# Cross attention of a decoder layer: row places ahead of the layernorm on VectorE, normalisation on ScalarE, and the expert plan in the same block

**Profile.** How to read it: one execution, slowest core, us unless ns; L and a number is a source line. 1 busy time by engine, 2 the same in 40 slices (tenths; PEclk the granted TensorE clock), 3 DMA queues, 4 the chain that set the end, 5 groups by cost and what they waited for, 6 DMA issues and landing times. The chain is left out here.

```text
span 1276.8 us, 29453 instructions
## 1 busy us (share of the span) xinstructions
PE 1069.5 (84%) x9255; PEld 769.2 (60%) x9255; DVE 813.0 (64%) x2193; ACT 697.3 (55%) x1271; POOL 642.6 (50%) x833
## 2 busy tenths in 40 slices
PE   3899999999999999676566542079999999999977
PEld 1355555555555555454343322079999999999933
DVE  1778778777777787166555554256666656566648
ACT  1778888888888885443333321045555555555500
POOL 1756666666666664015555555424444444444434
PEclk9899999999999999596768765589999999999989
DMA  2101010101101000111111111111111111111157
GB/s 69 34 10 34 10 34 8 33 11 38 33 8 33 0 1 2 33 34 59 51 50 42 34 34 34 46 47 49 48 46 47 47 44 48 44 49 44 39 169 230
DMA packets 76950, 55.09 MB, mean 43 GB/s; under 512 B 11206, under 2 KB 71760, under 8 KB 76896
## 3 DMA queue, kind: packets, MB, share of 16 engines
q1 hardware_dynamic: 56704, 33.13, 9.3%
q0 software_dynamic: 8416, 16.93, 4.0%
q10 hardware_dynamic: 11776, 4.36, 1.3%
HBM read 32.68 MB, written 22.16 MB: 43 GB/s over the span
## 5 line engine op out<-in xcount | busy, mean ns | idle before, releaser
L538 DVE SCALAR_TENSOR_TENSOR near<-ps,c_cw,near 128x512 f32<-128x512 f32 x256 | 177.3, 743 | 33.4 <-ACT near L444 32.8
L1478 DVE TENSOR_TENSOR f_hidden<-ps,f_silu 128x512 f32<-128x512 f32 x135 | 93.4, 692 | 128.2 <-ACT f_silu L1453 111.9
L857 POOL DMA_INDIRECT rows<-row,to x128 | 124.0, 969 | 59.0 <-issue 58.4
L1385 POOL DMA_INDIRECT results<-f_y,f_place x135 | 134.8, 998 | 33.7 <-POOL f_gate L1383 20.0
L1409 PE MATMUL ps<-f_xT,f_w 128*128 128x128 f32 x1080 | 143.7, 276 | 0.0
L1414 PE MATMUL ps<-f_xT,f_w 128*128 128x128 f32 x1080 | 143.5, 276 | 0.0
L1423 PE MATMUL ps<-f_w,f_hidden 128*128 128x128 f32 x1080 | 142.7, 275 | 0.0
L305 PE MATMUL ps<-near,qT 128*64 128x512 f32 x512 | 137.8, 616 | 5.8 <-POOL far L197 5.8
L197 POOL TENSOR_TENSOR near<-kpad,c_cw 128x1024 f32<-128x1024 f32 x64 | 121.4, 1917 | 38.7 <-ACT kpad L425 38.7
L1448 ACT COPY f_w<-w_all 128x512 f32 x135 | 83.6, 619 | 98.7 <-PE ps L1423 97.0
L305 PE MATMUL ps<-far,qT 128*64 128x512 f32 x512 | 132.6, 596 | 0.0
(11 more groups left out here) (200 smaller groups left out, 1857.3 us busy)
## 6 DMA issues: line engine op xcount, KB each, us to landing
f_row<-rows SPq DMA_DIRECT2D x135, 65.0 KB, 1.8
c_parts<-results SPq DMA_DIRECT2D x16, 512.0 KB, 4.6
staged<-in_L_ffn_w SPq DMA_DIRECT2D x24, 256.0 KB, 4.2
x_in<-in_x SPq DMA_DIRECT2D x16, 256.0 KB, 2.9
ctx_in<-in_ctx SPq DMA_DIRECT2D x16, 256.0 KB, 2.9
out<-c_done ACTq DMA_DIRECT2D x16, 256.0 KB, 3.8
results<-f_y,f_place POOLq DMA_INDIRECT x135, 2.3
rows<-row,to POOLq DMA_INDIRECT x128, 2.3
```

The source lines that it names most:

```text
L538: last = nc.vector.scalar_tensor_tensor(out=near[half][:, :, j, :], in0=ps_k, scalar=consts["cw"][:, o, 1:2], in1=near[half][:, :, j, :], ...
L857: pool.indirect_dma_start(rows, bass.IndirectOffsetOnAxis(to[p][:, t, n:n + 1], 0), row[p][:, t, n, :], None).then_inc(scattered, 16)
L1385: pool.indirect_dma_start(results, bass.IndirectOffsetOnAxis(place[s][:, 0:1], 0), y[s][:], None, bounds_check=last_place, oob_is_err=Fals ...
L1478: nc.vector.tensor_tensor(hidden[p][:], ps_3[p], silu[p][:], ALU.mult).then_inc(hidden_done, 1)
```

**Starting point.**

| | us |
|---|---|
| median of 3 runs (range) | 1277.85 (1277.18 to 1278.32) |
| the profiled execution's own time | 1278.51 |
| its span in the trace | 1276.8 |
| busy over the span: PE, VectorE, ScalarE, GpSimd | 1069.5, 813.0, 697.3, 642.6 |
| busy from 577 to 820 us: PE, VectorE, ScalarE, GpSimd | 117.2, 127.2, 69.1, 143.4 |
| granted TensorE clock from 577 to 820 us, share of full | 0.66 |
| the 128 scatter issues of line 857: start of the first and of the last | 577.2, 818.2 |
| residual's start of the units before any scatter (line 1109) | 550.50, 559.31, 569.79 |
| in a steady unit: rank read to row places (lines 1187 to 1193) | 622.17 to 623.00 |
| in a steady unit: residual to aggregated moments (lines 1109 to 1118) | 629.75 to 631.79 |

**Reference program.**

```python
x = layernorm(x + self_attention(x))
x = layernorm(x + cross_attention(x, ctx))        # scores, softmax, values; no heads
scores = x @ gate_w.T                             # 8192 tokens, 8 experts, top 2 by sparse mixer
for e in range(8):
    w_tok = mult1 * (idx[:, 0] == e) + mult2 * (idx[:, 1] == e)
    h = silu(x @ w1[e].T) * (x @ w3[e].T)
    out = out + w_tok[:, None] * (h @ w2[e].T)
x = layernorm(x + out)
```

**Change tried.** VectorE makes mixer weights and row places ahead of the layernorm's statistics and writes the places straight into the index tile that the scatter reads, so GpSimd's copy of them and the drain behind it fall away; an instruction of one element stands ahead of the scatters in their place. VectorE adds eps and negates the mean, GpSimd makes the power and the product of both, and ScalarE normalises with scale and bias. Residual and moments get two buffers. The ranks move from bank 7 to bank 0 of PSUM, with other waits. The semaphore of the scatters becomes one for each of two buffers. The plan's instructions move to the end of the cross-attention block, and that block waits for all scatters at its end; the plan's arithmetic is the same under other tile names.

```diff
-        ps_r = ps[:, 7, 448:480].rearrange("p (t e) -> p t e", t=TG)
+        ps_r = ps[:, 0, 448:480].rearrange("p (t e) -> p t e", t=TG)
...
         @block.gpsimd
-            def rsqrt(w):
-                pool.wait_ge(mv_done, w + 1)
-                nc.gpsimd.tensor_tensor(veps[:], mv[:, :, 1], consts["eps"][:, 0:mv.shape[1]], ALU.add).then_inc(veps_done, 1)
+            def moments_to_line(w, p):
                 pool.wait_ge(veps_done, w + 1)
-                nc.gpsimd.tensor_tensor(rstd[:], veps[:], consts["mhalf"][:, 0:TG], ALU.pow).then_inc(rstd_done, 1)
+                need(pool, x2_done, w - 1)
+                nc.gpsimd.tensor_tensor(rstd[p][:], veps[p][:], consts["mhalf"][:, 0:TG], ALU.pow).then_inc(rstd_done, 1)
+                pool.wait_ge(rstd_done, w + 1)
+                nc.gpsimd.tensor_tensor(bias[p][:], minus[p][:], rstd[p][:], ALU.mult).then_inc(bias_done, 1)
 
             def scatter(w, p):
+                need(pool, opened, w)
                 pool.wait_ge(row_x, 2 * w + 2)
                 pool.wait_ge(row_id, w + 1)
                 pool.wait_ge(weight_done, w + 1)
-                pool.wait_ge(offset_done, w + 1)
-                need(pool, scattered, 128 * (w - 1))
-                nc.gpsimd.tensor_tensor(to[p][:], target[:], zeros[:], ALU.add).then_inc(to_done, 1)
-                pool.drain()
+                pool.wait_ge(to_done, w + 1)
+                nc.gpsimd.tensor_tensor(gate_p[0:1, :], nought[0:1, :], nought[0:1, :], ALU.add).then_inc(opened, 1)
                 for t in range(TG):
                     for n in range(TOP):
                         pool.indirect_dma_start(rows, bass.IndirectOffsetOnAxis(to[p][:, t, n:n + 1], 0),
-                                                row[p][:, t, n, :], None).then_inc(scattered, 16)
+                                                row[p][:, t, n, :], None).then_inc(scattered[p], 16)
...
             skewed(pool, UNITS, LAG, START, body)
+            for p in range(2):
+                pool.wait_ge(scattered[p], 64 * UNITS)
...
         @block.tensor
             def x_transposes(u, p):
                 need(pe, x1T_sb, u)
+                need(pe, rank_read, u - 5)
...
             def p_transposes(w, p):
-                need(pe, rank_read, w - 2)
...
             def ranks(w):
                 pe.wait_ge(both_done, w + 1)
-                pe.wait_ge(res_done, upto(w + 3, UNITS))
+                pe.wait_ge(x1T_sb, upto(w + 6, UNITS))
...
         @block.scalar
+            def layernorm_apply(w, p):
+                act.wait_ge(bias_done, w + 1)
+                need(act, x2t_mm, w - 1)
+                need(act, x2_kept, w - 1)
+                for t in range(TG):
+                    last = nc.scalar.activation(x2[p][:, t, :], res[p][:, t, :], ACT.Identity,
+                                                bias=bias[p][:, t:t + 1], scale=rstd[p][:, t:t + 1])
+                last.then_inc(x2_done, 1)
...
                 if (w := stage(i, 3, UNITS)) is not None:
+                    layernorm_apply(w, 1 - p)
                     keep_x2(w, 1 - p)
...
         @block.vector
-            def layernorm_apply(w, p):
-                dve.wait_ge(rstd_done, w + 1)
-                need(dve, x2t_mm, w - 1)
-                need(dve, x2_kept, w - 1)
-                for t in range(TG):
-                    last = nc.vector.tensor_scalar(x2[p][:, t, :], res[:, t, :], mv[:, t, 0:1], rstd[:, t:t + 1],
-                                                   ALU.subtract, ALU.mult)
-                last.then_inc(x2_done, 1)
+            def moments_out(w, p):
+                dve.wait_ge(mv_done, w + 1)
+                nc.vector.tensor_scalar(veps[p][:], mv[:, :, 1], EPS, None, ALU.add)
+                nc.vector.tensor_scalar(minus[p][:], mv[:, :, 0], -1.0, None, ALU.mult).then_inc(veps_done, 1)
...
-                nc.vector.tensor_tensor(target[:], region[:], offset[:], ALU.add).then_inc(offset_done, 1)
+                need(dve, scattered[p], 64 * (w - p))
+                nc.vector.tensor_tensor(to[p][:], region[:], offset[:], ALU.add).then_inc(to_done, 1)
...
                 if (u := stage(i, 1, UNITS)) is not None:
                     bias_v(u, 1 - p)
+                if (w := stage(i, 5, UNITS)) is not None:
+                    mixer_weights(w, 1 - p)
+                    row_places(w, 1 - p)
                 if (w := stage(i, 3, UNITS)) is not None:
-                    layernorm_stats(w)
+                    layernorm_stats(w, 1 - p)
                 if (w := stage(i, 4, UNITS)) is not None:
                     copy_gate(w)
+                if (w := stage(i, 3, UNITS)) is not None:
+                    moments_out(w, 1 - p)
                 if (w := stage(i, 2, UNITS)) is not None:
                     normalise(w, p)
-                if (w := stage(i, 3, UNITS)) is not None:
-                    layernorm_apply(w, 1 - p)
-                if (w := stage(i, 5, UNITS)) is not None:
-                    mixer_weights(w, 1 - p)
-                    row_places(w)
 
             skewed(dve, UNITS, LAG, START, body)
+            dve.drain()
+            nc.vector.tensor_copy(last_b[:], carried[:]).then_inc(counted, 1)
             nc.vector.tensor_scalar(limits[:], consts["numbers"][:, 0:MT], float(WT), None, ALU.mult)
             dve.wait_ge(count_mm, 1)
...
-        cross_attention(nc, ps, consts, dram, x_all, rows, carried)
-        plan_tiles(nc, ps, consts, rows, carried, tile_row, tile_weights)
+        cross_attention(nc, ps, consts, dram, x_all, rows, carried, tile_row, tile_weights)
```

More of the change, by code:

```diff
@@ L733, in _, with cross_attention @@
             nc.tensor.matmul(ps[:, 4, 0:P], bv_wide[:], consts["woT"][:], start=True, stop=True).then_inc(bias_mm, 1)
-def cross_attention(nc, ps, consts, dram, x_all, rows, carried):
+def cross_attention(nc, ps, consts, dram, x_all, rows, carried, tile_row, tile_weights):
     TG = 4
@@ L767, in cross_attention @@
         inverse = tile("xinverse", [P, TG])
-        res = tile("xres", [P, TG, D])
+        res = [tile(f"xres{p}", [P, TG, D]) for p in range(2)]
         stats = tile("xstats", [P, TG, 6])
         mv = tile("xmv", [P, TG, 2])
-        veps = tile("xveps", [P, TG])
-        rstd = tile("xrstd", [P, TG])
+        veps = [tile(f"xveps{p}", [P, TG]) for p in range(2)]
+        minus = [tile(f"xminus{p}", [P, TG]) for p in range(2)]
+        rstd = [tile(f"xrstd{p}", [P, TG]) for p in range(2)]
+        bias = [tile(f"xbias{p}", [P, TG]) for p in range(2)]
         x2 = [tile(f"x2_{p}", [P, TG, D]) for p in range(2)]
@@ L794, in cross_attention @@
         offset = tile("offset", [P, TG, TOP])
-        target = tile("target", [P, TG, TOP], U32)
-        zeros = tile("xzeros", [P, TG, TOP], U32)
         to = [tile(f"to{p}", [P, TG, TOP], U32) for p in range(2)]
         row = [tile(f"row{p}", [P, TG, TOP, RW]) for p in range(2)]
+        nought, gate_p = tile("xnought", [P, 1]), tile("xgate", [P, 1])
         ps_xt, ps_ct, ps_q, ps_k, ps_v = (ps[:, n, :] for n in range(5))
@@ L813, in cross_attention @@
         pt_mm, pt_sb, o_mm, res_done = (sem(n) for n in ("pt_mm", "pt_sb", "o_mm", "res_done"))
-        mv_done, veps_done, rstd_done = (sem(n) for n in ("mv_done", "veps_done", "rstd_done"))
+        mv_done, veps_done, rstd_done, bias_done = (sem(n) for n in ("mv_done", "veps_done", "rstd_done", "bias_done"))
         x2_done, x2t_mm, x2T_sb, gate_mm, gate_sb = (
             sem(n) for n in ("x2_done", "x2t_mm", "x2T_sb", "gate_mm", "gate_sb"))
-        x2_kept, zeroed = sem("x2_kept"), sem("zeroed")
+        x2_kept = sem("x2_kept")
@@ L818, in cross_attention @@
         r_step, gap_done, powers_done, weight_done = sem("r_step"), sem("gap"), sem("powers"), sem("weight")
-        both_done, rank_mm, to_done, row_x, row_id = sem("both"), sem("rank_mm"), sem("to"), sem("row_x"), sem("row_id")
-        scattered, rank_read, offset_done = sem("scattered"), sem("rank_read"), sem("offset")
+        both_done, rank_mm, row_x, row_id = sem("both"), sem("rank_mm"), sem("row_x"), sem("row_id")
+        rank_read, to_done = sem("rank_read"), sem("to")
+        scattered = [sem(f"scattered{p}") for p in range(2)]
@@ L822, in cross_attention @@
+        opened = sem("opened")
         ctx_tiles = dram["ctx_1024"].rearrange("(t b) s e -> (b s) t e", b=BT)
+        MT = B * S // WT
+        last_b = tile("t_carried_b", [P, E], BF16)
+        row_count = tile("t_count", [P, E])
+        pad_at = tile("t_pad_at", [P, E], I32)
+        more_rows = tile("t_more", [P, E, MT])
+        limits = tile("t_limits", [P, MT])
+        tiles = tile("t_tiles", [P, E])
+        upto_e = tile("t_upto_e", [P, E, E])
+        ends = tile("t_ends", [P, E])
@@ new lines, in cross_attention @@
+        tile_base = tile("t_base", [P, E])
+        past = tile("t_past", [P, NT, E])
+        tile_expert = tile("t_expert", [P, NT])
+        is_e = tile("t_is_e", [P, NT, E])
+        based = tile("t_based", [P, NT, E])
```

(96 more changed lines are left out.)

**Predicted.** It took a new circle (normalisation, ScalarE's queue, gate, ranks, places, statistics, power) to bound a full unit at 13.9 us, ahead of GpSimd's 12. Units 34 and plan 12: 1277.85 - 34 - 12 = 1232 us, range 1212 to 1249.

**Outcome.** New time over old: 0.9601, so faster.

The kernel after takes 1227.69 us, median of 4 runs (1226.2 to 1228.79), beside 1278.09 us for the kernel before on the same chip: a ratio of 0.9601, with a 95% interval of 0.9589 to 0.9613. That is 50.4 us less. The span of its profile is 1227.0 us, and the experts' block begins at 783.32 us instead of 834.01, 50.7 us earlier: the whole difference lies ahead of it.

The account below looks back on a forecast made before the run.

Parts of the forecast that it names:

- 34 us in the units of cross attention: Cross-attention units: eleven full units gain 24 us, the last four about 4 each, the first lose some; 34 us net.
- 12 us from the plan: End of cross attention: the plan runs under the last unit's scatters, 12.9 us less, of which perhaps 1 returns.
- The mechanism: Cross attention: places ahead of statistics and normalisation on ScalarE let a scatter issue right behind power and product.
- its case for a slower kernel: Cross attention: new circle, VectorE waiting for ranks ahead of statistics, takes 17.5 us a unit; 1287 us, chance slower 0.02.
- eleven units with products: Full cross-attention units: each gains 2.2 us, eleven of them 24 us.
- The new circle: Full cross-attention unit: normalise, ScalarE's queue, transposed copy, gate, ranks, places, statistics, power end later than GpSimd; 13.9 us.
- Normalisation to last rank product: Stretch of the new circle: 10.6 us in the trace, less the exponent's 1.92 us wait for VectorE, becomes 8.7 us.
- GpSimd's own need: GpSimd alone in a cross-attention unit: 1.04 + 0.3 + 0.2 + 0.3 + 10.1 = about 12 us.
- the last four units: Cross-attention units with few products left: gain about 4 us each, down to GpSimd's own 12.
- the first units, before any scatter: Cross-attention units that ran at 10.5 us before any scatter: lose some of the gain, leaving 34 us net.

**Why the prediction was right, and where it was off.**

The forecast was 1232 us, 46 less than before, from two terms: 34 us in the units of cross attention and 12 us from the plan.

**The main cause.** Before, each unit went once round a circle: GpSimd's power, VectorE's normalisation behind it, the row places behind that, then GpSimd's eight scatters, which stood in front of the next power. It took 16.0 us a unit; in one of them VectorE waited 4.0 us for the power and GpSimd 3.2 for the places. The change cuts it. With everything else of the change kept and only the two cuts undone (VectorE normalises, places last) the kernel took 1252.8 us, 25.1 above the kernel after; with the index copy and drain put back as well 1268.5 us, another 15.7. The remaining 9.5 us to the 1278.0 of before are about what the plan costs when it alone is put back into its own block, 9.6 us.

**The mechanism held, its two halves did not add up as the prediction had them.** The prediction gave the gain to the new order and to ScalarE's normalisation together. Either is enough: with the order alone the kernel took 1228.5 us, with ScalarE's normalisation alone 1218.2, with both 1227.7. So the second half does not help, and where ScalarE normalises, the new order costs 9.5 us. The prediction had named this cost only as its case for a slower kernel, the ranks' wait ahead of the statistics at 17.5 us a unit. It is there, and much smaller: VectorE does weights and places for 1.9 us (625.22 to 627.16) ahead of the statistics and the gate copy, and TensorE waits 3.4 us a unit for that copy, where with the places last it waits 1.5 for it and 1.4 for the rank read. That is 0.5 of the 0.7 us a unit that the kernel with the places last gains over the eleven units with products.

**The new circle was the right one, and its parts were sized well for the first units.** The prediction had the next circle go from ScalarE's normalisation through its queue and the transposed copy to the gate and the ranks on TensorE, then to VectorE's places and statistics and back to the power. Forecast 13.9 us for a full unit, measured 13.6 in the four units from 617.36 us on. Normalisation to last rank product was put at 8.7 us, by leaving out the 1.92 us for which ScalarE's exponent had waited for VectorE, and was 8.6, although ScalarE's four passes took 1.65 us where VectorE's had taken 1.11. That is partly luck: the forecast priced neither these 0.5 us nor the 0.39 us that TensorE's ranks had waited before and no longer do. GpSimd's own need was put at 12 us and was 11.9 in a unit whose products are over.

**The term that was mis-sized is the units': 34 us forecast, 39.0 measured** by the end of the last scatter issue (819.16 before, 780.13 after). All three parts of it missed, and two of the misses cancel by luck. By the first scatter issue of each unit:

| | forecast, us | measured, us |
|---|---|---|
| eleven units with products | gain 24 | gain 31.0 (175.8 to 144.8) |
| the last four units | gain 16 | gain 8.9 (56.4 to 47.5) |
| the first units, before any scatter | loss 6 (24 + 16 - 34) | loss 0.85 (first issue at 578.01 instead of 577.16) |

The last four could not gain 4 us each, because two of them already took 12.3 and 12.2 us in the kernel before (784.82 to 797.10 to 809.34). The eleven took 13.2 us in the mean, not 13.9: those from 671.8 to 710.2 us took 12.8 and the eleventh 11.9. The rows of two units, one of 13.7 and one of 12.9 us, say why:

```profile
618.92 1.91 PE L935 MATMUL ps<-x1T,c_xwq 128*128 128x512 f32 x2
...
620.62 1.64 PE L938 MATMUL ps<-ctxT,c_xwk 128*128 128x512 f32 x2
...
622.30 0.69 ACT L1077 ACTIVATE xkT<-ps,c_xbk 128x512 f32<-128x512 f32 x1 [0.51 <-PE ps L938]
...
686.11 1.32 PE L935 MATMUL ps<-x1T,c_xwq 128*128 128x512 f32 x2
...
687.27 1.02 PE L938 MATMUL ps<-ctxT,c_xwk 128*128 128x512 f32 x2
...
688.94 0.71 ACT L1077 ACTIVATE xkT<-ps,c_xbk 128x512 f32<-128x512 f32 x1
```

The two products (queries and keys), which the transposes, the gate and the ranks wait behind, took 3.55 us in the earlier unit and 2.34 in the later. The granted clock was 0.50 of full and then 0.63 while the earlier ones ran (618.90 to 620.60, to 622.30), and 0.75 and then 1.00 in the later (686.10 to 687.30, to 688.30): it rose to the higher level earlier. Of these 1.2 us only a part comes back, because ScalarE's queue is the next to end (in the later unit it waits for no other engine from 684.54 to the end of the transposed copy at 691.31): it loses its wait of 0.51 us for the second product, and TensorE waits 0.86 us instead of 0.23 for the transposed copy. From normalisation to the last rank product it is 8.0 us instead of 8.6. In the kernel with the places last the same holds: a unit whose products took 1.91 and 1.91 us lasted 13.1 us, the next, with 1.35 and 1.02, 12.2. What made the clock rise earlier was not tried.

**The plan's term held:** 12 us forecast, 11.7 between the last scatter issue and the experts. Put back alone it costs 9.6 us. In the profile of that kernel the experts begin 15.1 us behind the last scatter issue instead of 3.2, but this issue starts 4.1 us earlier (775.04 instead of 779.17). Of these, 1.5 us are the price of the overlap: the last sixteen issues take 20.5 us from start to start instead of 22.0, in which, while VectorE works through the plan, one issue took 1.88 us and another 1.29 instead of 0.96. The other 2.7 us are there before the plan's arithmetic begins, and what gained them stays open.

**The index copy and drain** stood in the forecast only inside GpSimd's own time. On the old circle they are worth 15.7 us; in the kernel after, where GpSimd idles 1.85 us for the moments in a full unit, putting them back costs 4.8.

**What to carry to other kernels.**

Where two engines wait for each other once a unit, look in both queues for the work that stands between the two waits without needing them: an engine's queue is part of the circle. Cut the circle once, at the cheapest place, and measure each cut alone, because a second cut of the same circle may bring nothing, as here, and its reordering may sit on the next circle (here 9.5 us). The price of an instruction depends on this too: the same copy and drain cost 15.7 us on the circle and 4.8 beside it.

**What the runs showed of the hardware.**

GpSimd's indirect DMA issues are stretched by some VectorE instructions and not by others. In the kernel after, beside the plan:

```profile
762.24 1.28 DVE L1292 TENSOR_TENSOR t_past<-c_numbers,t_ends 128x1080 f32<-128x1080 f32 x1
762.47 1.88 POOL L897 DMA_INDIRECT rows<-row,to  x1 [0.30 <-issue]
...
763.67 1.27 DVE L1296 TENSOR_REDUCE t_expert<-t_past 128x135 f32<-128x1080 f32 x1
764.66 0.96 POOL L897 DMA_INDIRECT rows<-row,to  x1 [0.30 <-issue]
...
765.10 1.28 DVE L1300 TENSOR_TENSOR t_is_e<-t_expert,c_experts 128x1080 f32<-128x1080 f32 x1
765.92 1.29 POOL L897 DMA_INDIRECT rows<-row,to  x1 [0.30 <-issue]
766.46 1.28 DVE L1303 TENSOR_TENSOR t_based<-t_is_e,t_base 128x1080 f32<-128x1080 f32 x1
767.51 1.05 POOL L897 DMA_INDIRECT rows<-row,to  x1 [0.30 <-issue]
```

The three issues that began within a long VectorE instruction with two inputs from SBUF ended 0.82 to 0.83 us behind its end, and took 0.92, 0.33 and 0.09 us more than usual. The one that began within a reduction, which has one input, took its usual 0.96, and another that began at the end of a later reduction (768.87) took 1.02. By the Trainium skill, "SBUF — State Buffer", section "Who interferes with whom", a VectorE instruction with two SBUF inputs contends with a GpSimd instruction that reads SBUF, and a reduction never does. The trace agrees, with 1.88 and 1.29 us against 0.96, if the issue counts as such an instruction; that it does, because it reads its places from SBUF, is inferred and was not tried.
